# Layer 1 attention: softmax weights turned in 32x32 blocks by VectorE and DMA instead of by TensorE

### What is the reference?

```python
q = (x @ wq).reshape(B, T, H, HD).transpose(0, 2, 1, 3)      # B=8, T=256, H=32, HD=128
k = (x @ wk).reshape(B, T, KV, HD).transpose(0, 2, 1, 3)     # KV=8
v = (x @ wv).reshape(B, T, KV, HD).transpose(0, 2, 1, 3)
q = q * cos + _rotate_half(q) * sin
k = k * cos + _rotate_half(k) * sin
k = jnp.repeat(k, 4, axis=1); v = jnp.repeat(v, 4, axis=1)
scores = jnp.einsum('bhtd,bhsd->bhts', q, k) * (1.0 / np.sqrt(HD))
scores = jnp.where(tril, scores, -jnp.inf)
att = jax.nn.softmax(scores, axis=-1)
out = jnp.einsum('bhts,bhsd->bhtd', att, v)
x = _layernorm(x + out.transpose(0, 2, 1, 3).reshape(B, T, H * HD) @ wo)
```

### What does the change do?

Weights of a step (12 blocks of 128x128: four heads by three tiles) are no longer turned by TensorE, but for the last step. VectorE turns every 32x32 square in place within its 32 partitions (`blocks_turned`), one DMA writes the tile to memory, and four DMAs read it back with the squares' rows and columns exchanged (`blocks_out`, `blocks_in`), straight into the tile of the low half; ScalarE copies the high half out of it and VectorE subtracts (`blocks_high`, `blocks_low`). The product with V is done one step later (two slots for V), the Wo product too. The first tile's division by the sums goes from VectorE to ScalarE. The weights of the next group are split inside the last step of a group. Loads of x and Y are spread over the first steps. The last step still goes through TensorE.

```diff
+        BL, NB = 32, 3 * HG
+        p_sent = blocks.rearrange("p (s c q) -> p c s q", s=P // BL, c=NB)
+        p_lines = p_blocks.rearrange("(a s) (b r) -> b s a r", s=BL, b=P // BL)
+        pT_by_block = tuple(t[:].rearrange("p (a c q) -> p c a q", a=P // BL, c=NB) for t in pT)
...
+            def blocks_out(m):
+
+                sp.wait_ge(p_turned, 3 * m + 3)
+                if m > 0:
+                    sp.wait_ge(pT_in, 64 * m)
+                sp.dma_start(p_blocks, blocks).then_inc(p_out, 16)
+
+            def blocks_in(m):
+
+                sp.wait_ge(p_out, 16 * m + 16)
+                if m > 0:
+                    sp.wait_ge(o_done, 2 * m)
+                for i in range(P // BL):
+                    dst = pT[1][i * BL:(i + 1) * BL, :].bitcast(F32).rearrange("p (a r) -> p a r", a=P // BL)
+                    sp.dma_start(dst, p_lines[i]).then_inc(pT_in, 16)
...
+            for m in range(STEPS - 1):
+                blocks_out(m)
+                blocks_in(m)
+                if m + 3 < B:
+                    load_xT(m + 3)
+                if 2 * m < B:
+                    load_y(2 * m)
+                    load_y(2 * m + 1)
+                if m % B == 2 and m // B + 1 < G:
+                    load_qkv(m // B + 1)
+                if m % B == B - 1:
+                    load_wo(m // B + 1)
...
-                pe.wait_ge(k_lo, m + 1)
-                pe.wait_ge(q_lo, 2 * m + 2)
...
+                pe.wait_ge(k_rot, m + 1)
+                pe.wait_ge(q_rot, 2 * m + 2)
+                pe.wait_ge(masked, 8 * m)
                 for h in range(HG):
                     mm = pe.matmul(bank[:, SQ0, h * P:(h + 1) * P], q32[:, h, 0:P], k32[:, 0:P], start=True, stop=True)
                 mm.then_inc(s_done, 1)
+                pe.wait_ge(k_lo, m + 1)
+                pe.wait_ge(q_lo, 2 * m + 2)
...
-            def step(n, b, g, g_rows):
+            def step(n, b, g, g_rows, odd):
                 if not isinstance(n, int) or n >= 2:
                     scores(n - 1)
                 project(n, b, g)
-                turn(n - 1)
+                if not isinstance(n, int) or n >= 3:
+                    rows(n - 3, g_rows)
                 if not isinstance(n, int) or n >= 2:
-                    rows(n - 2, g_rows)
-                values(n - 1)
-
-            step(1, 1, 0, 0)
-            pe.wait_ge(xt_in[2], 32)
-            step(2, 2, 0, 0)
-            pe.wait_ge(xt_in[3], 32 * (B - 3))
-            with pe.Fori(3, B) as b:
-                step(b, b, 0, 0)
+                    values(n - 2, odd)
...
+            def normalised(m):
+                act.wait_ge(rinv_done, 2 * m + 1)
+                for h in range(HG):
+                    t = p[:, h, 2 * P:3 * P]
+                    act.activation(t, t, ACT.Copy, scale=rinv[:, h:h + 1]).then_inc(p_ready, 1)
...
+            def blocks_high(m):
+                act.wait_ge(pT_in, 64 * m + 64)
+                if not (isinstance(m, int) and m == 0):
+                    act.wait_ge(o_done, 2 * m)
                 for i in range(3):
-                    act.wait_ge(p_turned, 3 * m + 1 + i)
-                    if i == 0 and not (isinstance(m, int) and m == 0):
-                        act.wait_ge(o_done, 2 * m)
+                    c = slice(4 * i, 4 * i + 4)
+                    act.activation(pT_by_block[0][:, c], pT_by_block[1][:, c].bitcast(F32), ACT.Copy).then_inc(pT_hi, 1)
...
-            def step(n):
+            def step(n, odd, split=None):
+                if not isinstance(n, int) or n >= 3:
+                    outputs(n - 3)
+                softmax(n - 1, 1 - odd)
+                projected(n)
+                normalised(n - 1)
                 if not isinstance(n, int) or n >= 2:
-                    outputs(n - 2)
-                softmax(n - 1)
-                projected(n)
+                    blocks_high(n - 2)
                 keys(n)
-                if isinstance(n, int) and n == 1:
-                    turned(n - 1)
-                    queries(n, 0)
-                else:
-                    queries(n, 0)
-                    turned(n - 1)
+                if split is not None:
+                    split_qkv(split)
+                queries(n, 0)
...
+            def blocks_turned(m):
+
+                dve.wait_ge(p_ready, 8 * m + 8)
+                if not (isinstance(m, int) and m == 0):
+                    dve.wait_ge(p_out, 16 * m)
+                for c, keys_of in ((slice(0, 8, 2), slice(2 * P, 3 * P)), (slice(1, 8, 2), slice(0, P)), (slice(8, 12), slice(P, 2 * P))):
+                    dve.transpose(p_sent[:, c], p[:, :, keys_of].rearrange("p h (s q) -> p h s q", q=BL)).then_inc(p_turned, 1)
+
+            def blocks_low(m):
                 for i in range(3):
                     dve.wait_ge(pT_hi, 3 * m + 1 + i)
+                    c = slice(4 * i, 4 * i + 4)
+                    t = pT_by_block[1][:, c]
+                    dve.tensor_tensor(t, t.bitcast(F32), pT_by_block[0][:, c].bitcast(F32), ALU.subtract).then_inc(pT_lo, 1)
...
-            def step(n, b_rows, split=None, complete=None):
-                scored(n - 1, None if isinstance(n, int) and n < 2 else n - 2)
+            def step(n, odd, b_rows, split=None, complete=None):
+                scored(n - 1, 1 - odd, None if isinstance(n, int) and n < 3 else n - 3)
+                normalised(n - 1, 0)
                 keys(n)
-                normalised(n - 1)
+                normalised(n - 1, 1)
+                if not isinstance(n, int) or n >= 2:
+                    blocks_low(n - 2)
+                blocks_turned(n - 1)
                 queries(n, 0)
                 queries(n, 1)
                 if complete is not None:
                     statistics(complete)
-                turned(n - 1)
-                if not isinstance(n, int) or n >= 2:
-                    accumulate(n - 2, b_rows)
+                if not isinstance(n, int) or n >= 3:
+                    accumulate(n - 3, b_rows)
                 if split is not None:
                     split_wq(split)
...
+            def step(n, split=None):
                 pool.wait_ge(k_parts, n + 1)
                 pool.tensor_tensor(k32, k32, tmp[:, HG, :], ALU.add).then_inc(k_rot, 1)
                 pool.wait_ge(k_hi, n + 1)
                 pool.tensor_tensor(k[1], k32, k[0].bitcast(F32), ALU.subtract).then_inc(k_lo, 1)
+                if split is not None:
+                    split_kv(split)
                 for i in range(2):
                     rotate_queries(pool, n, i)
-
-            def split_qkv(g):
-                pool.wait_ge(w_hi, 4 * g - 2)
-                for part in kv_parts:
-                    ins = low_half(pool, part, g)
-                ins.then_inc(wkv_lo, 1)
-                pool.wait_ge(w_hi, 4 * g)
-                low_half(pool, q_parts_of[1], g).then_inc(wq1_lo, 1)
-
-            def split_wo(g):
-                pool.wait_ge(w_hi, 4 * g + 1)
-                low_half(pool, o_part, g).then_inc(wo_lo, 1)
-
-            def group(g):
-                if not isinstance(g, int):
-                    split_qkv(g)
-                    step(g * B)
-                step(g * B + 1)
-                split_wo(g)
-                with pool.Fori(2, B) as b:
-                    step(g * B + b)
+                if split is not None:
+                    split_q(split)
```

More of the change, by code:

```diff
@@ L1377, in _, with attention1 @@
             epilogue(B - 1)
-def attention1(nc, x2, x2T_hi, x2T_lo, w_attn, w_ffn, b2_row, cos, sin, mask, ident, stage, early, rows_t, raw1, b2, Y, x2T_stored, Wk, Wv, Wq, bank, turned_q, turned_k, vT, weights, handed, mhalf, begun):
+def attention1(nc, x2, x2T_hi, x2T_lo, w_attn, w_ffn, b2_row, cos, sin, mask, ident, stage, early, rows_t, raw1, b2, Y, x2T_stored, Wk, Wv, Wq, bank, turned_q, turned_k, vT, weights, handed, mhalf, begun, blocks, p_blocks):
     G, HG, HD = 8, 4, 128
@@ L1409, in attention1 @@
         Q0, KVB, S0, SQ0, Y0 = 0, 2, 3, 5, 6
[L1411 to L1412 removed]
+        xt_in, y_in = sem("xt_in"), sem("y_in")
+        raw_in, p_out, pT_in = sem("raw_in"), sem("p_out"), sem("pT_in")
+        XT_LOADS, Y_LOADS = 32 * (B - 2), 16 * B
         w_hi, wkv_lo, wq0_lo, wq1_lo, wo_lo = sem("w_hi"), sem("wkv_lo"), sem("wq0_lo"), sem("wq1_lo"), sem("wo_lo")
@@ L1458, in _, with load_qkv, load_wo @@
         def _(sp):
[L1459 to L1469, removed]
+            def blocks_out(m):
[10 more added lines that the diff above has]
+                    sp.dma_start(dst, p_lines[i]).then_inc(pT_in, 16)
+            def load_qkv(g):
                 sp.wait_ge(wo_lo, g)
                 sp.dma_start(raw, wa[:, g, 0:KV + QO]).then_inc(raw_in, 16)
+            def load_wo(g):
                 sp.wait_ge(wkv_lo, g)
@@ L1475, in _, with load_xT, load_y @@
                 sp.dma_start(raw[:, 0:QO], wa[:, g, KV + QO:]).then_inc(raw_in, 16)
-            sp.wait_ge(ffn_in, 32)
+            def load_xT(b):
+                sp.wait_ge(x2T_stored, 32 * (b + 1))
```

(232 more changed lines are left out.)

33 lines of the change are left out of this document (15 added, 18 removed).

### What does the profiler show before the change?

The page is one execution under the profiler, slowest core; times in us unless marked ns, Lnnn a source line. Parts: engine busy times, 40 slices in busy tenths (PEclk is TensorE's granted clock), DMA queues, the critical chain, the costliest instruction groups (busy, mean ns, idle before and its releaser), DMA issues. The chain is left out here.

```text
span 2186.0 us, 45039 instructions
## 1 busy us (share of the span) xinstructions
PE 2129.5 (97%) x14656; PEld 1868.8 (85%) x14656; DVE 1502.5 (69%) x4832; ACT 1067.4 (49%) x2791; POOL 739.6 (34%) x656
## 2 busy tenths in 40 slices
PE   7899999998999999999999999999999999999998
PEld 5677777766899999999999999999999997888886
DVE  5466666665777778777777777778787895333336
ACT  6888887883444434444445345444444443222222
POOL 5454454422323333324324324234233235110011
PEclk9999999999999999999999999999999999999999
DMA  2121101123500000000000001001000000100002
GB/s 92 40 69 49 48 10 38 39 78 114 229 0 20 30 0 19 29 0 19 29 0 19 29 0 47 1 0 48 0 0 19 0 0 30 30 22 26 19 19 77
DMA packets 19833, 73.06 MB, mean 33 GB/s; under 512 B 2624, under 2 KB 3136, under 8 KB 17600
## 3 DMA queue, kind: packets, MB, share of 16 engines
q1 hardware_dynamic: 19776, 72.36, 9.3%
HBM read 55.57 MB, written 16.78 MB: 33 GB/s over the span
## 5 line engine op out<-in xcount | busy, mean ns | idle before, releaser
L1640 ACT ACTIVATE kept_rows<-kept_rows,a_nmax 128x128 f32<-128x128 f32 (+1 forms) x512 | 227.4, 446 | 63.1 <-DVE a_nmax L1734 61.9
L986 DVE CUSTOM_DVE_ANT_0 kept_weights<-bank,kept_mask 128x256 f32<-128x256 f32 (+1 forms) x512 | 152.1, 353 | 126.7 <-issue 79.5
L1654 ACT ACTIVATE kept_turned_q<-kept_rows 128x256 fp32r<-128x256 f32 x126 | 52.8, 419 | 362.7 <-POOL kept_rows L1453 362.7
L1453 POOL TENSOR_TENSOR kept_rows<-kept_rows,kept_weights 128x512 f32<-128x512 f32 x126 | 163.6, 1298 | 190.4 <-DVE kept_weights L49 190.4
L1848 POOL TENSOR_TENSOR kept_weights<-kept_weights 128x256 f32<-128x256 f32 x63 | 46.6, 740 | 511.3 <-DVE kept_weights L49 511.3
L26 PE MATMUL bank<-a_XT_hi,kept_Wq_lo 128*128 (+1 forms) x768 | 214.4, 279 | 0.0
L25 PE MATMUL bank<-a_XT_lo,kept_Wq_hi 128*128 (+1 forms) x768 | 214.4, 279 | 0.0
L24 PE MATMUL bank<-a_XT_hi,kept_Wq_hi 128*128 (+1 forms) x768 | 214.4, 279 | 0.0
L24 PE MATMUL bank<-a_Wo_hi,kept_turned_q 128*128 128x512 f32 x512 | 206.8, 404 | 0.0
L25 PE MATMUL bank<-a_Wo_lo,kept_turned_q 128*128 128x512 f32 x512 | 201.2, 393 | 0.0
L26 PE MATMUL bank<-a_Wo_hi,a_o_lo 128*128 128x512 f32 x512 | 200.5, 392 | 0.0
(11 more groups left out here) (352 smaller groups left out, 6612.9 us busy)
## 6 DMA issues: line engine op xcount, KB each, us to landing
kept_stage<-w_attn SPq DMA_DIRECT2D x7, 1536.0 KB, 6.1
kept_stage<-w_attn SPq DMA_DIRECT2D x8, 1024.0 KB, 4.8
kept_raw<-w_ffn SPq DMA_DIRECT2D x8, 513.0 KB, 3.5
kept_rows<-xT SPq DMA_DIRECT2D x8, 512.0 KB, 5.7
l_X<-x SPq DMA_DIRECT2D x8, 512.0 KB, 3.9
x<-l_X SPq DMA_DIRECT2D x16, 256.0 KB, 2.0
x2T_hi<-kept_stage SPq DMA_DIRECT2D x8, 512.0 KB, 4.3
x2T_lo<-kept_stage SPq DMA_DIRECT2D x8, 512.0 KB, 5.2
```

Of the source, the lines that this page charges most:

```text
L986: dve.tensor_tensor_reduce(t, src, msk, -SCALE, BIG, ALU.add, ALU.min, nmax[:, st, j:j + 1]).then_inc(masked, 1)
L1453: eng.tensor_tensor(q32[:, hs, :], q32[:, hs, :], tmp[:, hs, :], ALU.add).then_inc(q_rot, 1)
L1640: act.activation(t, t, ACT.Exp, bias=nmax[:, j:j + 1], scale=-1.0, accum_out=rsum[:, j:j + 1]).then_inc(exp_done, 1)
```

### What were the times without the change?

| | |
|---|---|
| median of 3 runs | 2187.34 us (2186.01 to 2187.43) |
| profiled execution, its own time | 2187.78 us |
| its span | 2186.0 us |
| TensorE (PE) busy | 2129.5 us, 97% |
| VectorE (DVE) busy | 1502.5 us, 69% |
| ScalarE (ACT) busy | 1067.4 us, 49% |
| GpSimd (POOL) busy | 739.6 us, 34% |
| 800 to 1000 us: PE, DVE, ACT, POOL busy | 200.00, 157.56, 88.59, 69.09 us |
| DMA queue 1 | 72.36 MB, 9.3% of 16 engines |

### What was predicted before the run?

TensorE was taken to bound layer 1's attention without a gap, at 19.87 us a step. 2187 us, less 26 us from 62 steps, plus 10 us lost elsewhere, gave 2171 us, range 2132 to 2214 us.

### Did it help?

Change in run time: +0.24%.

| | before | after |
|---|---|---|
| median | 2187.34 us (9 runs, 2185.57 to 2189.83) | 2191.33 us (9 runs, 2188.64 to 2197.60) |
| ratio, 95% interval | | 1.0024 [1.0013, 1.0035] |
| profiled execution, its own time | 2187.78 us | 2197.60 us |
| its span | 2186.0 us | 2195.8 us |

The kernel became 0.24% slower: a small difference, but the whole interval lies above 1. The execution that was profiled after the change is the longest of its nine, 6 us above their median, so what follows explains its 9.8 us of span (2195.8 - 2186.0), of which about 4 us (2191.33 - 2187.34) are typical.

The account below looks back on a forecast made before the run.

Parts of the forecast that it names:

- the term for everything outside the ordinary steps: Extra pipeline stage at the end, VectorE's statistics in the last group, splits at seven group boundaries: 10 us lost together, guessed.
- What TensorE is relieved of: Layer 1 attention: twelve weight turns leave TensorE, 1.23 us a step, at most 76 us over 62 steps.
- The loop that eats most of it: VectorE rotation, GpSimd subtraction, score products: 2.96 us slack, VectorE 2.54 us later, 0.8 us short, step 19.45 us.
- The price of a block turn: VectorE: three 128x512 block turns ahead of the query rotation take 1.89 us, like three subtractions, 0.63 us each.
- the strongest road: Strongest way to end slower: strided block turns cost 0.95 us each, step 20.4 us, kernel about 2230 us; slower 0.32.
- The way through memory: The weights' trip through memory has most of a step and should stay hidden.
- the statistics: VectorE's statistics in the last group; part of the guessed 10 us lost together.
- the extra stage: One more stage of pipeline at the end; part of the guessed 10 us lost together.
- the splits that the forecast had in mind: Splits at seven group boundaries; part of the guessed 10 us lost together.

Follow-up runs that it names:

- the kernel with all three edits: Changed kernel with block turns behind both query rotations, Wo's high half between the query halves, and ScalarE's group loop written out: 2130.03 us, 0.9750 of before.

### Why was the prediction wrong?

The forecast was 2171 us, faster; it came to 2191.3 us, slower. The main cause of the measured outcome is the order of VectorE's work: the block turns stand ahead of the query rotation that TensorE waits for. With them moved behind it, and nothing else, the kernel took 2144.35 us instead of 2191.33 us. The forecast had this loss in its sum, at 0.8 us in each of 62 steps. The step that failed is the term for everything outside the ordinary steps, put at 10 us.

- **What TensorE is relieved of: right.** The twelve transposes of the softmax weights filled 1.23 us of a step of 19.87 us on an engine without gaps, 76 us over the 62 steps that the forecast counted (63 sets of weights in fact). With the block turns moved behind the query rotation, Wo's high half moved into an idle place of ScalarE and ScalarE's loop written out, TensorE is full again and a step takes 18.6 us, against a sum of 18.64 us; the kernel takes 2130.03 us.
- **The loop that eats most of it: right for the ordinary step, and a little too pessimistic.** The forecast said that the work put ahead of the query rotation on VectorE would use up the slack of 2.96 us in the loop rotation, GpSimd, scores, leave TensorE 0.8 us short and make the step 19.45 us. VectorE reached the rotation 2.34 us later and not 2.54; TensorE lost 0.63 us, and most ordinary steps took 19.1 to 19.3 us. The order of three 0.63 us instructions was worth 47 us; of the 53.2 us between the two profiled spans, 29.4 lie in the 44 ordinary steps.
- **The price of a block turn: right.** Three took 1.88 us, as three subtractions of that size. The forecast gave slower a chance of 0.32, and the strongest road it named there was a block turn of 0.95 us, which by its sum gave about 2230 us, above its own range. The kernel did end slower, but by another road.
- **The way through memory: right.** It stays hidden but for one step, in which ScalarE waited 2.99 us and which grew by 1.0 us. With the turns moved later ScalarE waits some 20 us for it in all, and the step is 18.6 us.
- **"10 us lost together, a guess" for the boundaries, the statistics and the extra stage: this step failed.** Against the steps of before, the profiled execution lost 8.1 us in the steps with a new Wo and one that was long for another reason, 11.6 us at five boundaries, 2.4 us in the last three steps, 0.9 us at the start and 12.6 us behind step 63, 35.6 us in all. The forecast reckoned with 26 us back from 62 steps at 0.42 us each; 44 ordinary steps at 0.58 us each gave back 25.7 us. That the two agree is chance. Had all 62 steps kept that gain, they would have given 36 us, so by the forecast's own way of adding the lost term is 46 us in the profiled execution and about 40 us in the median one, in place of 10.
  - The Wo steps, which the forecast did not name: the copy of 1.90 us stood on ScalarE ahead of V's high half, in a step where nothing had slack any more. Moved into an idle place of the same step, it gave 10.4 us.
  - The boundaries: not the splits that the forecast had in mind, but the jump back of ScalarE's loop, whose body the change had written out over eight steps to give the steps alternate slots and to place the split. Without the jump the same splits cost next to nothing and the kernel gained 10.8 us.
  - The ends: TensorE's products with V and with Wo come one step later, so at the end one stage more stands alone, a Wo product of 5.6 us and a V product of 2.1 us, 7.7 us, for which nothing is saved at the start, where TensorE waits anyway (44.05 us busy from 520 to 580 us, 52.22 before). With its waits the stage came to 8.8 us, and to 8.3 us in the kernel with all three edits. The remaining 3.8 us behind step 63 are a later landing of the feed-forward layer's first weights and TensorE's lower clock behind the wait for it; the kernel with all three edits does not have them. All this is read from the traces and was not tested by itself, nor was the cost of the statistics.

The forecast treated the small places as an afterthought because before the change all of them were hidden. They were hidden by slack which the same change used up: with the block turns moved back alone, a step with a new Wo was 19.1 us and not 20.9.

### What carries over to other kernels?

When work moves from the full engine to a half empty one, look for the loop that it joins and put it behind what the full engine waits for: the share of busy time (VectorE 69%) said that there was room, the order decided whether it was used. A change that takes the slack out of a steady step can uncover each irregular step, so count those one by one, from the positions of one repeated instruction, before trusting a per-step gain. And writing out a loop body for convenience can put a stop at the jump back, here 2.6 to 2.9 us; let it fall where the engine has time, or write out the whole loop.

### What was not expected of the hardware?

- ScalarE's jump back over eight written-out steps, by estimate some 250 ScalarE instructions (from 314 in 200 us), cost 2.6 to 2.9 us each time (up to 3.6 us in the kernel with the block turns moved) and, by the difference of the counts, three instruction packets; the loop over single steps before had no such stop.
- At two of the five boundaries, waits of TensorE of 1.96 and 1.91 us were followed by 5 us with a granted clock of 0.66, partly at the lower level; at the other three, waits of 1.58, 1.62 and 1.77 us were followed by 1.00. At the start of the feed-forward layer a wait of 3.04 us was followed by 0.50 for 5 us, and waits of 2.05 us (kernel before) and 2.03 us (all three edits) by 1.00. So the length of the last wait alone does not decide it.
- The 16 DMA engines went from 9.3% to 25.1% of the span on queue 1, with 99 MB more to move, and the subtractions on VectorE stayed at 0.68 us and the projections on TensorE at 0.28 us.
- One GpSimd instruction did get slower, the low half of the keys: 0.74 us in all 63 steps before, a median of 2.53 us after. It reads two operands from SBUF. The VectorE subtractions beside it (a_pT_lo) read one operand from a PSUM bank before and read both from SBUF now. In the first step, which has no such subtraction beside it, it still takes 0.74 us. In every other step but one it ends 0.6 us behind the last of them; in that one, a boundary step, it took 0.74 us and the three subtractions 2.43 us instead of 1.88. The rows read as if the two could not run side by side; this was not tested by itself. It costs the step nothing: GpSimd waits another 3.27 us for VectorE behind it, and TensorE wants the low half of the keys only at 1117.49. The rows, before and after:

```profile
1106.47 0.74 POOL L1850 TENSOR_TENSOR kept_turned_q<-kept_weights,kept_turned_q 128x256 fp32r<-128x256 f32 x1 [0.53 <-ACT kept_turned_q L1650]
```

```profile
1106.51 2.54 POOL L1984 TENSOR_TENSOR kept_turned_q<-kept_weights,kept_turned_q 128x256 fp32r<-128x256 f32 x1 [0.81 <-ACT kept_turned_q L1717]
```
